# The extra products of a head pipeline move from the score banks to the bank of transposed probabilities, and the pipeline's lags are counted in heads

## The edit

The extras get a bank and counters of their own. In all batches but the last that bank is TB, which the transposed probabilities use too; in the last it is F3, unused by then. The score banks go to heads alone, by the head's number. An instruction that lags is looked up by `lagging`, which counts heads and skips extras. In a step of ScalarE the exponential now comes ahead of the copies to `oaT` and `prT`. VectorE handles an extra in its own step, ahead of the next head's maximum as before.

```diff
-TURN = [sum(kind != "rest" for kind, _ in HEAD_STEPS[:k + 1]) for k in range(len(HEAD_STEPS))]
-NTURNS = TURN[-1]
-
-COPIED = [sum(kind not in ("rest", "result", "back") for kind, _ in HEAD_STEPS[:k + 1]) for k in range(len(HEAD_STEPS))]
-NCOPIED = COPIED[-1]
+EXTRAS = [step for step in HEAD_STEPS if step[0] not in ("rest", "head")]
+EXTRA_AT = {step: n + 1 for n, step in enumerate(EXTRAS)}
+
+HEAD_OF = [m if kind == "head" else N2 + k - FINISH_AT if FINISH_AT <= k < FINISH_AT + 5 else -N2 for k, (kind, m) in enumerate(HEAD_STEPS)]
+
+
+def lagging(k, lag):
+
+    m = HEAD_OF[k] - lag
+    return m if 0 <= m < N2 else None
+
+
+TB_USES = [use for k, step in enumerate(HEAD_STEPS)
+           for use in ([step] if step in EXTRA_AT else []) + ([("head", lagging(k, 2))] if lagging(k, 2) is not None else [])]
...
+
+        def extra_bank(b):
+
+            return F3 if is_last(b) else TB
...
-        s_ps = sem("s_ps", NTURNS)
-        s_out = sem("s_out", NCOPIED)
+        s_ps = sem("s_ps", N2)
+        pr_r = sem("pr_r", N2)
+        extra_ps = sem("extra_ps", len(EXTRAS))
+        qs_r = sem("qs_r", 2 * NT)
+        ymT_r = sem("ymT_r", NT)
...
-            def free(b, turn):
-
-                ahead = len(score_banks(b))
-                if turn > ahead:
-                    before = TURN.index(turn - ahead)
-                    what, y = HEAD_STEPS[before]
-                    if what == "result":
-                        wait(pe, xout_r, b, y + 1)
-                    elif what == "back":
-                        wait(pe, on_r, b, y + 1)
-                    else:
-                        wait(pe, s_out, b, COPIED[before])
+                yield from steps(b, CLOSE_AT, len(HEAD_STEPS))
+
+            def copied(b, use):
+
+                what, n = use
+                if what == "head":
+                    wait(pe, pT_r, b, n + 1)
+                elif what == "queries":
+                    wait(pe, qs_r, b, n + 1)
+                elif what == "back":
+                    wait(pe, on_r, b, n + 1)
+                elif what == "mixed":
+                    wait(pe, ymT_r, b, n + 1)
+                else:
+                    wait(pe, xout_r, b, n + 1)
+
+            def free_for(b, use):
+
+                n = TB_USES.index(use)
+                if use[0] == "head" and is_last(b):
+                    wait(pe, pT_r, b, use[1] - 1)
+                elif is_last(b):
+                    if EXTRA_AT[use] > 1:
+                        copied(b, EXTRAS[EXTRA_AT[use] - 2])
+                elif n:
+                    copied(b, TB_USES[n - 1])
...
+                S, TP, bank_x = score_banks(b), probs_banks(b), extra_bank(b)
                 for k in range(first, end):
-                    kind, x, turn = step_of(k)
-                    bank_k = S[turn % len(S)]
-                    if kind == "head":
-                        for odd in range(0 if x % 2 else 2):
-                            free(b, turn + odd)
-                    elif kind != "rest":
-                        free(b, turn)
+                    kind, x = step_of(k)
+                    if (kind, x) in EXTRA_AT:
+                        free_for(b, (kind, x))
...
                     if kind == "head" and x % 2 == 0:
                         i, p = x // HS, x % HS // 2
                         j, r = 2 * i + p // (NP // 2), p % (NP // 2)
                         if r == 0:
-                            wait(pe, s_out, b, COPIED[STEP_AT["queries", j]])
+                            wait(pe, qs_r, b, j + 1)
                         for odd in range(2):
                             half = slice(DS * odd, DS * odd + DS)
-                            pe.matmul(S[(turn + odd) % len(S)][:, :], qs[half, j % 3, r, :], keys[half, p, :], start=True, stop=True).then_inc(s_ps[0], 1)
+                            if x + odd >= len(S):
+                                wait(pe, pr_r, b, x + odd - len(S) + 1)
+                            pe.matmul(S[(x + odd) % len(S)][:, :], qs[half, j % 3, r, :], keys[half, p, :], start=True, stop=True).then_inc(s_ps[0], 1)
...
                     if kind == "result":
-                        wait(pe, s_out, b, COPIED[STEP_AT["mixed", x]])
+                        wait(pe, ymT_r, b, x + 1)
                         wait(pe, WoG_r, b, 1)
                         for e in range(NE // 2):
-                            last = pe.matmul(bank_k[:, 0:P], ymT[:, e, :], WoG[:, e, :], start=(e == 0), stop=(e == NE // 2 - 1))
-                        last.then_inc(s_ps[0], 1)
-                    kind, m, turn = step_of(k - 2)
-                    if kind == "head":
-                        wait(pe, s_out, b, COPIED[k - 2])
-                        if m >= len(TP) or is_last(b):
-                            wait(pe, pT_r, b, m - len(TP) + 1)
+                            last = pe.matmul(bank_x[:, 0:P], ymT[:, e, :], WoG[:, e, :], start=(e == 0), stop=(e == NE // 2 - 1))
+                        last.then_inc(extra_ps[0], 1)
+                    m = lagging(k, 2)
+                    if m is not None:
+                        wait(pe, pr_r, b, m + 1)
+                        free_for(b, ("head", m))
                         transposes(TP[m % len(TP)], lambda j: pr[:, m % NPR, j * P:(j + 1) * P]).then_inc(p_T[0], 1)
-                    kind, m, turn = step_of(k - 3)
-                    if kind == "head" and m % 2:
+                    m = lagging(k, 3)
+                    if m is not None and m % 2:
...
                 for k in range(first, end):
-                    kind, m, _ = step_of(k - 4)
-                    if kind == "head" and m % GROUP == GROUP - 1:
-
-                        c, i = m // GROUP, m // HS
-                        wait(s, o_ps, b, c + 1)
-                        s.activation(oaT[:, GROUP // 2 * (c % NG):GROUP // 2 * (c % NG + 1), :].rearrange("p h q -> p (h q)"), OB[:, 0:GROUP // 2 * P], ACT.Copy).then_inc(oa_r[0], 1)
-                    kind, m, _ = step_of(k - 2)
-                    if kind == "head":
-                        wait(s, p_T, b, m + 1)
-                        s.activation(prT[:, m % 3, :], TP[m % len(TP)][:, :], ACT.Copy).then_inc(pT_r[0], 1)
-                    kind, x, turn = step_of(k)
-                    bank_k = S[turn % len(S)]
+                    kind, x = step_of(k)
                     if kind == "queries":
-                        wait(s, s_ps, b, turn)
-                        s.activation(qs[:, x % 3, :, :].rearrange("p a t -> p (a t)"), bank_k[:, :], ACT.Copy).then_inc(s_out[0], 1)
+                        wait(s, extra_ps, b, EXTRA_AT[kind, x])
+                        s.activation(qs[:, x % 3, :, :].rearrange("p a t -> p (a t)"), bank_x[:, :], ACT.Copy).then_inc(qs_r[0], 1)
...
-                        s.activation(pr[:, x % NPR, :], bank_k[:, :], ACT.Exp, bias=nmax[:, x % NPR:x % NPR + 1], accum_out=den[:, i % 2, h:h + 1]).then_inc(s_out[0], 1)
+                        s.activation(pr[:, x % NPR, :], S[x % len(S)][:, :], ACT.Exp, bias=nmax[:, x % NPR:x % NPR + 1], accum_out=den[:, i % 2, h:h + 1]).then_inc(pr_r[0], 1)
                     if kind == "mixed":
-                        wait(s, s_ps, b, turn)
+                        wait(s, extra_ps, b, EXTRA_AT[kind, x])
...
-                        of = bank_k[:, :].rearrange("d (g e t) -> d g e t", g=OGN, t=TG)
-                        s.activation(to, of, ACT.Copy).then_inc(s_out[0], 1)
+                        of = bank_x[:, :].rearrange("d (g e t) -> d g e t", g=OGN, t=TG)
+                        s.activation(to, of, ACT.Copy).then_inc(ymT_r[0], 1)
+                    m = lagging(k, 4)
+                    if m is not None and m % GROUP == GROUP - 1:
+
+                        c, i = m // GROUP, m // HS
+                        wait(s, o_ps, b, c + 1)
+                        s.activation(oaT[:, GROUP // 2 * (c % NG):GROUP // 2 * (c % NG + 1), :].rearrange("p h q -> p (h q)"), OB[:, 0:GROUP // 2 * P], ACT.Copy).then_inc(oa_r[0], 1)
+                    m = lagging(k, 2)
+                    if m is not None:
+                        wait(s, p_T, b, m + 1)
+                        s.activation(prT[:, m % 3, :], TP[m % len(TP)][:, :], ACT.Copy).then_inc(pT_r[0], 1)
                     if k + 1 == end or mark_of(k + 1) > mark_of(k):
                         yield mark_of(k)
...
-                    kind, m, _ = step_of(k - 1)
+                    kind, m = step_of(k)
                     if kind == "result":
-                        wait(v, s_ps, b, TURN[k - 1])
-                        v.tensor_tensor(xout[:, m, :], S[TURN[k - 1] % len(S)][:, 0:P], (x5 if is_last(b) else xout)[:, m, :], ALU.add).then_inc(xout_r[0], 1)
-                    kind, m, turn = step_of(k - 1)
+                        wait(v, extra_ps, b, EXTRA_AT[kind, m])
+                        v.tensor_tensor(xout[:, m, :], bank_x[:, 0:P], (x5 if is_last(b) else xout)[:, m, :], ALU.add).then_inc(xout_r[0], 1)
                     if kind == "back":
```

(103 more changed lines are left out.)

## What the kernel has to compute

```python
q = jnp.einsum('btc,hdc->bhtd', x, Wq)            # 16 heads of 64
k = jnp.einsum('btc,hdc->bhtd', x, Wk)
v = jnp.einsum('bthe,bted->bhtd', mix_v, proj_v)  # top-2 mixture of 8 experts
scores = jnp.einsum('bhid,bhjd->bhij', q * scale, k)
probs = jax.nn.softmax(scores, axis=-1)
attn = jnp.einsum('bhij,bhjd->bihd', probs, v)
res = jnp.einsum('bthe,bthd,efd->bthf', mask_o, attn, Wo)
return res.sum(axis=2)
```

## The kernel as it stood

| | before |
|---|---|
| time, median of 3 (lowest to highest) | 2916.2 us (2912.69 to 2916.86) |
| profiled execution, its time | 2917.86 us |
| its span | 2916.1 us |
| TensorE busy | 2366.7 us (81%) |
| ScalarE busy | 1376.5 us (47%) |
| VectorE busy | 1523.5 us (52%) |
| GpSimd busy | 786.1 us (27%) |
| granted TensorE clock, mean | 0.935 |

### One profiled run, no edit

The page is one execution under the profiler, slowest core; times in us unless marked ns, Lnnn a source line. Parts: engine busy times, 40 slices in busy tenths (PEclk is TensorE's granted clock), DMA queues, the critical chain, the costliest instruction groups (busy, mean ns, idle before and its releaser), DMA issues. The chain is left out here.

```text
span 2916.1 us, 41850 instructions
## 1 busy us (share of the span) xinstructions
PE 2366.7 (81%) x15724; PEld 1368.1 (47%) x15724; DVE 1523.5 (52%) x2621; ACT 1376.5 (47%) x2944; POOL 786.1 (27%) x373
## 2 busy tenths in 40 slices
PE   3887688878788878888888888888788888896587
PEld 2344334554355434554345543554345543554465
DVE  4332774356743576336653567435763447446733
ACT  0344235652365525754356533665256542563264
POOL 1000471015600255003630047001550029004500
PEclk7896898999999989999999999999999999897699
DMA  2110110112100120003100121001200022000101
GB/s 78 39 61 1 29 45 1 30 45 58 34 16 16 50 64 22 16 16 79 45 12 16 59 58 34 8 23 44 70 22 16 16 68 61 1 23 26 23 24 40
DMA packets 210690, 101.16 MB, mean 35 GB/s; under 512 B 137367, under 2 KB 189620, under 8 KB 210492
## 3 DMA queue, kind: packets, MB, share of 16 engines
q1 hardware_dynamic: 205052, 95.74, 12.0%
q10 hardware_dynamic: 5440, 2.75, 0.4%
HBM read 77.48 MB, written 20.99 MB: 34 GB/s over the span
## 5 line engine op out<-in xcount | busy, mean ns | idle before, releaser
L771 POOL TENSOR_TENSOR prod<-pv,mixv 128x1024 f32<-128x1024 f32 x218 | 632.9, 2933 | 256.8 <-DVE vals L1597 222.2
L1636 DVE TENSOR_REDUCE nmax<-bank 128x1 f32<-128x512 f32 x512 | 338.5, 686 | 512.9 <-PE bank L1073 512.7
L1280 ACT ACTIVATE prT<-bank 128x512 f32<-128x512 f32 x512 | 306.6, 599 | 492.4 <-PE bank L786 487.8
L713 POOL TENSOR_TENSOR rstd<-vareps,minus_half 128x4 f32<-128x4 f32 x48 | 49.4, 1029 | 1500.5 <-DVE vareps L1388 1500.5
L1293 ACT ACTIVATE pr<-bank,nmax 128x512 f32<-128x512 f32 x512 | 350.2, 687 | 85.0 <-DVE nmax L1636 84.7
L786 PE MATMUL bank<-ident,pr 128*128 128x128 f32 x2048 | 337.1, 289 | 45.3 <-ACT prT L1280 44.5
L786 PEld LDWEIGHTS bank<-ident,pr 128*128 128x128 f32 x2048 | 231.3, 145 | 275.4 <-issue 264.0
L1179 ACT ACTIVATE arena<-bank 128x512 f32<-128x512 f32 x256 | 152.9, 597 | 424.4 <-PE bank L902 399.0
L1485 DVE TENSOR_TENSOR arena<-bank,arena 128x512 f32<-128x512 f32 x256 | 175.3, 687 | 298.7 <-ACT arena L1179 140.2
L1110 PE MATMUL bank<-prT,vals 128*64 128x128 f32 x3584 | 253.2, 284 | 76.1 <-ACT prT L1280 76.1
L902 PE MATMUL bank<-h1T,Wg 128*128 128x512 f32 x512 | 280.6, 631 | 33.5 <-ACT arena L1179 30.6
(11 more groups left out here) (239 smaller groups left out, 3082.1 us busy)
## 6 DMA issues: line engine op xcount, KB each, us to landing
Wg<-in_L_ffn_Wg SPq DMA_DIRECT2D x64, 256.0 KB, 2.7
Wu<-in_L_ffn_Wu SPq DMA_DIRECT2D x64, 256.0 KB, 3.1
Wd<-in_L_ffn_Wd SPq DMA_DIRECT2D x64, 256.0 KB, 3.8
out_rows<-on SPq DMA_DIRECT2D x32, 512.0 KB, 2.6
onR<-out_rows SPq DMA_DIRECT2D x32, 512.0 KB, 4.1
xin<-in_L_attn_x SPq DMA_DIRECT2D x8, 256.0 KB, 5.5
mask_rows<-masko SPq DMA_DIRECT2D x8, 256.0 KB, 4.3
maskR<-mask_rows SPq DMA_DIRECT2D x8, 256.0 KB, 6.9
```

Source lines behind the costliest of these rows:

```text
L771: g.tensor_tensor(*value_piece(n), ALU.mult).then_inc(vprod_r[0], 1)
L1280: s.activation(prT[:, m % 3, :], TP[m % len(TP)][:, :], ACT.Copy).then_inc(pT_r[0], 1)
L1636: v.tensor_reduce(nmax[:, m % NPR:m % NPR + 1], S[turn % len(S)][:, :], X_AXIS, ALU.max, negate=True).then_inc(nmax_r[0], 1)
```

## Measured

The kernel needs nearly the same time, 0.39% less.

| | before | after |
|---|---|---|
| time, median of 20 (lowest to highest) | 2918.25 us (2909.42 to 2931.42) | 2907.14 us (2901.94 to 2914.16) |
| ratio to before, 95% interval | | 0.9961 (0.9948 to 0.9974) |
| span of the profiled execution | 2916.1 us | 2902.4 us |
| TensorE busy | 2366.7 us | 2432.1 us |
| span less TensorE busy | 549.4 us | 470.3 us |

What follows compares the result with a forecast made beforehand. TensorE, busy 81% of the span and working in order, was taken to bound the kernel. 40 + 60 + 75 - 75 - 30 = 70 us off gave 2846 us, 8 in 10 between 2790 and 2905.

Steps and rivals of the forecast that it cites:

- The lag in heads: Value products waiting 90.7 us for `prT`, straight behind their transposes: counting lags in heads was to take 75 us off.
- Scores behind an extra's copy: Score products waiting behind extras' copies (`on` 46.9 us, others 28.8): extras leaving the score banks was to take 60 us off.
- Extras waiting for TB: In seven of eight batches extras wait until ScalarE empties TB: 75 us added, six in ten waits not filled.
- The exponential first: In ScalarE's step, exponential before copies: 40 us off score products' waits for `pr`, 30 us added by the later `prT` copy.
- the later `prT` copy: Copy behind an exponential of 0.68 us: lengthens the 44.5 us of transposes waiting for TB by some 30 us.
- The waits for `pr`: Score products waiting 60.5 us behind `pr` on TensorE: 40 us was to come off.
- The change removes no arithmetic: On TensorE, busy 81% of the span: the chance lies in idle time, of which four rows hold 242.6 us.
- The likeliest case: Whole kernel: 70 us off, 2846 us; faster by over 0.2% given a chance of 0.84.
- the case for a slower kernel: No extra's wait filled (126 us), TB delaying every second transpose (157 us), 175 off: 3024 us at worst; slower 0.12.
- half of TB's cost: Slower case with half of the 157 us for TB's single bank holding up every second transpose: about 2940 us.

## Afterwards

### Why the prediction was wrong

The main cause of the measured outcome: the change holds a gain of 72 us, and ScalarE's new order of work, the exponential ahead of the copy out of TB, takes most of it back. With that order undone and all else as changed the kernel took 2843.1 us (0.9761 of the time before), against 2907.1 us (0.9961) as changed. Their intervals lie far apart. In the traces TensorE's transposes and extras waited 240 times for the copy `prT` with the new order, 171.1 us in all, and 109 times with the old one, 73.6 us.

**The lag in heads: right as a mechanism, smaller as time.** The prediction took 75 us off for value products that no longer stand right behind the transposes they need. Their waits for `prT` fell from 90.7 us to 2.5. The lags alone, in the kernel before, gave 52 us (0.9808), as some of the waits moved to the score products (136.2 us before, 169.4 then).

**Scores behind an extra's copy: right as a row, smaller as time.** It took 60 us off; 75.7 us of such waits went. But with the old order, moving the extras out of the score banks gave 20 us (2863.6 to 2843.1, intervals that overlap), and the traces put all of it in the last batch, where the extras have F3 to themselves (435.1 to 415.1 us). In the batches between, an experts stretch and a heads stretch together took 334.3 to 334.8 us with lags alone and 332.5 to 336.5 with extras in TB (copies first in both): there the move bought nothing. With the exponential first it even cost 15 us (2892.2 to 2907.1).

**Extras waiting for TB: right.** Forecast 75 us, measured 86.4; with ScalarE's old order it is 53.4.

**The exponential first: this step failed, by its price for the later `prT` copy.** The prediction took 40 us off for shorter waits of score products for `pr` and charged 30 us for the later copy, a net gain of 10. Measured against the same kernel with the old order, the first term held: 42.8 us, and 35.5 with the extras left in the score banks. The second was 97.5 us (68.4 with the extras in the score banks), and the order is a net loss of 58 us by the ratios (36). Thirty us are some 44 delays of one exponential, 0.68 us. The size of one delay was about right: at a place that can be set side by side the copy starts 0.79 us later, 0.69 of it the exponential. The number was not: transposes waited for `prT` 137 times instead of 14, and the extras' waits, which were priced without the new order, went from 53.4 us to 86.4. ScalarE standing still for VectorE's maximum plays a small part. From the end of a head's transposes to the start of its copy 328.8 us passed in all (58.6 with the old order); ScalarE ran the exponentials in 225.9 of them and was idle in 61.7 (23.3). The extras in TB make the order some 22 us dearer; the rest of its cost needs no shared bank.

**The waits for `pr` had not gone either.** Beside the kernel before, the row fell from 60.5 to 8.6 us. But in 44 of 256 pairs the second score product now starts late, and 39.8 us of that pass while the first one runs and are booked as busy time. The fall is 12.1 us, not 51.9.

**"The change removes no arithmetic", so idle time taken off is time taken off: wrong as a way of reading.** TensorE's idle time fell by 79.1 us, about what the sum said, while its busy time rose by 65.4 us. The hidden waits are 39.8 us of that. The other 25.6 us, a term that the prediction put at nothing, were not taken apart. The clock was at 1.2 GHz for 422 us instead of 379, but with the old order it was so for 421 us, and there only 11.3 us are left over in the same way. The Trainium skill, "Perfetto Trace Analysis", section "Identifying the Most-Contended Engine", warns that matmul busy time is no good measure of how near TensorE is to its peak; here the trace agrees, 65.4 us more busy in a kernel 11 us faster.

**What hid in the same change as a gain** was the separate wait for each product of a pair. With one wait for both the changed kernel took 2930.8 us (1.0052). The Trainium skill, "TensorE: Matmul & The Clock Gate", section "Part 3: Packing small matmuls — row/col tiling", says that matmuls on different row groups run at the same time; the traces agree, 1.13 us for a pair released together and 1.12 us for one product alone. So a pair released together is cheap, but here holding the first one back for the sake of the pair cost more. The waits are as long either way (217.5 us joined, 219.5 apart); the time at 1.2 GHz is not, 492 us joined and 422 apart, which makes the clock the likelier cause, and no run shows it.

The likeliest case, 2846 us, is near what the kernel does with the copies first, 2843.1, but that agreement is in part luck: without its 10 us for the order the sum comes to 60 us off, and it has terms that missed in opposite directions (the move to TB was worth less in the middle batches, the separate waits had an effect the sum did not price). In the case for a slower kernel, the sum at half of TB's cost comes to 2946 us, not 2940; nothing hung on it.

### What to carry to other kernels

On an engine that works in order, put the instruction whose input is surely there ahead of the one that still waits for another engine. The price of the wrong order is not one delay but as many as there are steps at which somebody comes for what the late instruction frees: count them, here 240 waits instead of 109. A copy that empties the only bank of its kind deserves that place. When a row of waits shrinks, see whether busy time of the same instructions grew: 39.8 us here had moved from one to the other. And when a change bundles an order, a lag and a bank, run them apart: here two of the three without the third were worth six times the whole (72 us against 11).

### What the runs showed of the hardware

A matmul on 64 rows that starts while its neighbour on the other 64 rows is running runs beside it: in the pair at 1994.94 us of the changed kernel the second starts 0.59 us late and both are done 1.71 us after the first start, where two in a row would take 2.24 (twice the 1.12 us of one alone). The overlap needs no common start: it is there in 34 of the 44 pairs that start apart.

The granted clock answered to filler work of transposes alone. With 12 of them ahead of each of two long waits and 4 ahead of each of two short ones, it was 0.83 instead of 0.57 over the 20 us from the start of its fall, and the kernel's time did not move (0.9962 against 0.9961).
